# Row maxima of the scores handed to the softmax in two halves of the heads, with a new table of times

## The chip, the cores and the metric

The kernel runs on one core of one Trainium2 chip. The metric is device time in microseconds (us), the median of several executions. The core's engines run on their own instruction streams and meet through semaphores: TensorE (PE; PEld is its weight load), VectorE (DVE), ScalarE (ACT), GpSimd (POOL) and SyncE (SP), which here issues every DMA.

## The reference, cut to what matters

Four cross attention layers follow one another, each on the output of the one before. There are 8 samples of 256 tokens and 64 context rows, with 256 features. Layer 0 has 32 query heads on 8 key heads and an additive mask. Layers 1 and 2 have 16 heads and attend over 320 keys (256 tokens and 64 context rows); layer 3 has 16 heads, 64 keys and a norm ahead. Layers 1 to 3 end in an MLP of 1024 hidden features.

```
scores = einsum('bkgld,bksd->bkgls', q, k) * scale + mask      # layer 0
attn   = softmax(scores, axis=-1)
out    = einsum('bkgls,bksd->bkgld', attn, v) @ Wo + bo
x      = norm(out + hidden_state) * gamma + beta
# layers 1 to 3, the last part
out = gelu(norm(attn_out) @ w1 + b1) @ w2 + b2 + residual
```

## The kernel before, in words

Each (layer, sample) pair passes four stages. A loads tokens, makes queries and keys, splits them into bf16 terms, writes these to DRAM and loads them back as the "stack" (`stacks`), whose partitions hold the terms of the products, a mask row (96) and two rows for the negated maximum (97 and 98). S multiplies stack by stack, one token block of 128 at a time (`scores`, L694), and DVE takes each row's maximum (`maximum`, L1110; in layer 0 after a mask addition, L1103). O computes the scores again, transposed (`scores_t`, L721 and L727), with rows 97 and 98 of the stack in the product, so that the maximum is subtracted by it; ACT takes the exponential and PE multiplies by the values (`values`, L751). M divides, projects, adds, normalises and runs the MLP.

Between S and O lies a chain that this text calls the hand-over: DVE negates the maxima and takes a bf16 high and low part (`peaks_terms`, L1116 and L1119), PE turns them so that heads lie on partitions (`peaks_turn`, L706), DVE copies them out of PSUM (`peaks_out`, L1129), and SP sends them to rows 97 and 98 of the stack (`peaks_load`, L1458). In the code before, every step takes all heads: one pass after the last score of the sample, two DMAs, one for the high and one for the low part.

Four samples are in work at once: while O works on sample k, S works on k+1, A on k+2 and M on k-1. What each engine runs next is fixed: `TIMES` gives each step of a sample a time in each kind of layer (three columns: layer 0, layers 1 and 2, layer 3), `timetable` lists the steps of a sample at these times, repeated steps at a pitch named with a "+", and `whole_order` sorts all steps of all samples by them. The times are only keys for the sort. Each engine then runs its own steps in that order, whatever they wait for. The scores of S use two PSUM banks in turn (ring S0), and so do the turned maxima; a bank is free again when DVE has read it (`wait_free`).

## Time and profile before

| | |
|---|---|
| median of 3 runs | 1432.31 us (1430.03 to 1433.28) |
| the profiled execution's own time | 1441.92 us |
| its span, first to last instruction | 1440.1 us |
| mean granted clock of TensorE | 0.842 |
| busy: PE, DVE, ACT, POOL | 80%, 63%, 38%, 31% |

The page divides the span into 40 slices of 36 us. Layer 0 fills about 60 to 350 us, layers 1 and 2 about 350 to 1130 us, and layer 3 the rest. A sample takes some 37.7 us in layer 0, 41.7 us in layers 1 and 2, and 36.2 us in layer 3. A row of a timeline has start and length in us, engine, line, operation, output and input, a count, and in brackets how long the engine had been idle and what ended the idling.

### The profile page before, as it was taken

The page shows a single profiled execution, that of the slowest core. Times are in us where ns is not written, and L with a number is a line of the kernel's source. Part 1 is how long each engine was busy: PE and PEld are TensorE (multiplying, and loading weights), DVE is VectorE, ACT ScalarE, POOL GpSimd, SP SyncE. Part 2 cuts the span into 40 slices and gives each one's busy share as a digit, 9 for nine tenths or more (in the row PEclk, how much of TensorE's full clock was granted, in tenths as well). Part 3 has the DMA queues.
Part 4 walks back from the last instruction along what each step waited for, and adds up shares of the span by engine and source line. Part 5 has one row for each costly group of instructions (what it writes and reads, how often), then busy time and mean ns, then how long its engine had stood idle before and what let it go on. Part 6 is the DMA issues. An engine that isn't in the chain of part 4 may idle for free. (4 is left out here: it accounts for less than half of the span.)

```text
span 1440.1 us, 26185 instructions
## 1 busy us (share of the span) xinstructions
PE 1149.1 (80%) x9520; PEld 861.0 (60%) x9520; DVE 911.2 (63%) x2609; ACT 550.7 (38%) x1090; POOL 449.0 (31%) x443
## 2 busy tenths in 40 slices
PE   1266666676687999999999899999898878888775
PEld 1234444453455777776777677777677666666554
DVE  1368877776767656667566756665865676666432
ACT  5022222221234444664445545455444323333221
POOL 2011111131114432433334533332333453333222
PEclk9986666665777989999899989999989878888877
DMA  2433333334524454334553445532423332223100
GB/s 58 64 60 65 62 60 64 63 72 85 107 56 114 96 99 77 83 76 92 93 107 68 110 88 99 100 64 60 99 67 73 88 85 63 62 61 71 24 17 22
DMA packets 101352, 107.03 MB, mean 74 GB/s; under 512 B 22104, under 2 KB 90856, under 8 KB 97000
## 3 DMA queue, kind: packets, MB, share of 16 engines
q1 hardware_dynamic: 101224, 105.35, 35.5%
q8 instruction: 77, 1.26, 0.4%
q14 instruction: 51, 0.42, 0.1%
HBM read 74.82 MB, written 29.83 MB: 73 GB/s over the span
## 5 line engine op out<-in xcount | busy, mean ns | idle before, releaser
L1110 DVE TENSOR_REDUCE peak<-bank 128x1 f32<-128x320 f32 (+1 forms) x544 | 262.9, 497 | 197.2 <-PE bank L694 194.0
L694 PE MATMUL bank<-stacks 97*128 97x64 bf16 (+1 forms) x1280 | 209.8, 264 | 102.5 <-DMA stacks<-k_terms 51.7
L694 PEld LDWEIGHTS bank<-stacks 97*128 97x128 bf16 x1280 | 84.9, 109 | 196.5 <-DMA stacks<-k_terms 56.1
L960 ACT ACTIVATE p_lat<-bank 128x512 f32<-128x512 f32 x256 | 148.3, 601 | 116.3 <-PE bank L727 114.0
L1331 POOL TENSOR_TENSOR h_t_lo<-h_full,h_t_hi 128x512 fp32r<-128x512 f32 x96 | 123.5, 1287 | 95.0 <-DVE h_t_hi L1209 95.0
L1261 POOL TENSOR_TENSOR c_t_lo<-c_raw,c_t_hi 128x256 fp32r<-128x256 f32 x32 | 23.3, 728 | 388.8 <-DVE c_t_hi L977 388.8
L590 PE MATMUL bank<-w_hi,h_t_hi 128*128 128x256 f32 x384 | 118.3, 308 | 11.5 <-POOL h_t_lo L1331 11.3
L751 PE MATMUL bank<-p_ctx,va_ctx 128*32 128x256 f32 x1280 | 118.2, 446 | 11.1 <-DVE o_t L1147 10.7
L721 PE MATMUL bank<-stacks 99*64 99x256 bf16 x640 | 81.9, 357 | 52.0 <-DMA stacks<-peak_t 51.9
L590 PE MATMUL bank<-y_t_hi,w_hi 128*128 128x256 f32 x384 | 118.3, 308 | 3.8 <-POOL y_t_lo L1325 3.5
L727 PE MATMUL bank<-stacks 99*128 99x256 bf16 x512 | 105.3, 298 | 8.3 <-ACT p_lat L960 4.8
L591 PE MATMUL bank<-y_t_lo,w_hi 128*128 128x256 f32 x384 | 110.0, 286 | 0.0
L592 PE MATMUL bank<-y_t_hi,w_lo 128*128 128x256 f32 x384 | 109.5, 285 | 0.0
L908 ACT ACTIVATE va_ctx<-bank 64x128 f32<-64x128 f32 x64 | 17.4, 271 | 239.4 <-PE bank L592 238.6
L591 PE MATMUL bank<-w_lo,h_t_hi 128*128 128x256 f32 x384 | 107.7, 280 | 0.0
L592 PE MATMUL bank<-w_hi,h_t_lo 128*128 128x256 f32 x384 | 107.6, 280 | 0.0
L933 ACT ACTIVATE h_full<-bank,col 128x256 f32<-128x256 f32 x192 | 79.9, 472 | 65.0 <-PE bank L592 52.0
L916 ACT ACTIVATE o_full<-bank,col 128x256 f32<-128x256 f32 x64 | 26.9, 471 | 199.2 <-PE bank L621 199.2
L590 PEld LDWEIGHTS bank<-w_hi,h_t_hi 128*128 128x128 f32 x384 | 72.9, 190 | 19.7 <-issue 16.9
L721 PEld LDWEIGHTS bank<-stacks 99*64 99x64 bf16 x640 | 28.7, 129 | 91.2 <-DMA stacks<-peak_t 56.4
L590 PEld LDWEIGHTS bank<-y_t_hi,w_hi 128*128 128x128 f32 x384 | 75.4, 196 | 12.6 <-issue 8.6
L1138 DVE TENSOR_TENSOR p_lat<-bank,p_lat 128x512 f32<-128x512 f32 x64 | 42.8, 685 | 57.6 <-PE bank L721 53.5
(132 smaller groups left out, 2986.3 us busy)
## 6 DMA issues: line engine op xcount, KB each, us to landing
stacks<-k_terms SPq DMA_DIRECT2D x96, 160.0 KB
q_terms<-q_term SPq DMA_DIRECT2D x192, 64.0 KB
stacks<-q_terms SPq DMA_DIRECT2D x32, 384.0 KB
w_raw<-in_w SPq DMA_DIRECT2D x38, 256.0 KB, 3.4
stacks<-q_terms SPq DMA_DIRECT2D x32, 256.0 KB
k_terms<-k_term SPq DMA_DIRECT2D x96, 80.0 KB
x_in<-y_out SPq DMA_DIRECT2D x24, 256.0 KB, 4.9
xc<-x_in SPq DMA_DIRECT2D x24, 256.0 KB, 4.2
```

Of the source, the lines that this page charges most:

```text
L590: pe.matmul(dst, a[0], b[0], start=first, stop=False)
L591: pe.matmul(dst, a[0], b[1], start=False, stop=False)
L592: return pe.matmul(dst, a[1], b[0], start=False, stop=last)
L694: last = pe.matmul(tile(S0, n)[:, i * cfg.keys:(i + 1) * cfg.keys], stack_q(s)[0:KS, h0 + i, t * P:(t + 1) * P], stack_k(s)[0:KS, (h0 + i) ...
L721: last = pe.matmul(tile(T0, n)[half:half + SC, i // 2 * S:(i // 2 + 1) * S], stack_k(s)[0:KST, h * cfg.kvheads // cfg.heads, cfg.c0:cfg.c0 ...
L727: last = pe.matmul(tile(T0, n)[:, t * S:(t + 1) * S], stack_k(s)[0:KST, h, t * P:(t + 1) * P], stack_q(s)[0:KST, h, :], start=True, stop=True)
L751: last = pe.matmul(tile(O0, g)[VW * i:VW * (i + 1), 0:S], a, b, start=(t == 0), stop=(t == parts - 1), tile_position=(0, VW * i))
L933: act.activation(h_full[:, n % 2, i, :], tile(M0, cfg.m_h + n)[:, i * S:(i + 1) * S], ACT.Gelu_apprx_tanh, bias=column(cfg, "b1", 2 * n + ...
L960: act.activation(dst.rearrange("p a s -> p (a s)"), src, ACT.Exp).then_inc(exp_done, 1)
L1110: dve.tensor_reduce(peak[:, t, h0:h0 + cfg.spu], src, AX.X, ALU.max).then_inc(peak_done, 1)
L1138: dve.tensor_tensor(st_tmp[:, g % 2, :, :], tile(T0, g)[:, :].rearrange("p (a s) -> p a s", a=2), mk[s.par][:, :].unsqueeze(1).to_broadcas ...
L1331: pool.tensor_tensor(h_t[1][:, 2 * n:2 * n + 2, :], h_full[:, n % 2, :, :], h_t[0][:, 2 * n:2 * n + 2, :].bitcast(F32), ALU.subtract)\
```

## The change

The hand-over is done twice for each sample, for the first and for the second half of the heads. `score_at` reorders the scores so that both token blocks of the first half of the heads come first; then one use of a bank of the ring is given to the first half's turned maxima (`neg_use(0)`), and the scores of the second half take the uses behind it (`score_use`). Each half has its own tile `peak_t`, its own semaphore `max_loaded` and one DMA, which writes rows 97 and 98 together. `scores_t` waits for the first half at its first use and for the second half at the middle one. All the times of `TIMES` are new.

```diff
@@
+    def score_use(self, n):
+        return n + (n >= self.neg_use(0))
+    def neg_use(self, half):
+        return self.s_uses + 1 if half else self.s_uses // 2 + (2 if self.latent else 1)
@@ TIMES, some of its lines
-    "A q.term":        ( 15.859,  14.430,  20.890),
+    "A q.term":        ( 14.357,  13.983,  20.335),
-    "S neg":           ( 34.663,  32.784,  29.190),
+    "S neg":           ( 15.675,  15.671,  13.077),
+    "S neg+":          ( 14.457,  15.801,  16.291),
-    "M norm":          ( 12.943,   8.944,   8.781),
+    "M norm":          ( 21.451,   9.470,   9.398),
@@ timetable
-    chain("S", "neg", "neg.turn", "neg.out", "neg.load")
+    for unit in ("neg", "neg.turn", "neg.out", "neg.load"):
+        repeat("S", unit, 2, "neg")
@@
+        def score_at(cfg, n):
+            per = cfg.s_uses // 4
+            return n // per % 2, n // (2 * per) * cfg.half + n % per * cfg.spu
+        def turned_peaks(cfg, half):
+            return tile(S0, cfg.neg_use(half))[:, :].bitcast(BF16)[0:cfg.heads, 0:S]
@@ PE
-            def peaks_turn(s, _):
+            def peaks_turn(s, half):
+                use = cfg.neg_use(half)
+                wait_free(pe, s, S0, use)
+                pe.wait_ge(neg_done, after(neg_done, s, half + 1))
                 for t in range(QT):
-                    wait_free(pe, s, S0, cfg.s_uses + t)
-                    pe.wait_ge(neg_done, after(neg_done, s, t + 1))
-                    for a in range(2):
-                        last = pe.transpose(tile(S0, cfg.s_uses + t)[:, :].bitcast(BF16)[0:cfg.heads, a * P:(a + 1) * P],
-                                            neg_peak[:, t, a, 0:cfg.heads], ident16[:, :])
-                    last.then_inc(bank_full[slot(S0, cfg.s_uses + t)], 1)
+                    last = pe.transpose(turned_peaks(cfg, half)[:, t * P:(t + 1) * P],
+                                        neg_peak[:, half, t, 0:cfg.heads], ident16[:, :])
+                last.then_inc(bank_full[slot(S0, use)], 1)
@@ scores_t
-                if n == 0:
-                    pe.wait_ge(max_loaded[s.par], after(max_loaded[s.par], s, ALL))
+                if n % (cfg.st_uses // 2) == 0:
+                    loaded = max_loaded[n // (cfg.st_uses // 2)][s.par]
+                    pe.wait_ge(loaded, after(loaded, s, ALL))
@@ DVE
+            def peaks_terms(s, half):
+                dve.wait_ge(peak_done, after(peak_done, s, cfg.s_uses // 2 * (half + 1)))
+                heads = slice(half * cfg.half, (half + 1) * cfg.half)
+                hi, lo = neg_peak[:, half, :, 0:cfg.half], neg_peak[:, half, :, cfg.half:cfg.heads]
+                dve.tensor_scalar(hi, peak[:, :, heads], -1.0, None, ALU.mult).then_inc(neg_h, 1)
...
+                dve.tensor_copy(peak_t[half][0:cfg.heads, :], turned_peaks(cfg, half)).then_inc(peak_t_ready, 1)
@@ SP
-                sp.wait_ge(peak_t_ready, after(peak_t_ready, s, ALL))
-                for a in range(2):
-                    sp.dma_start(stack_q(s)[MAX_ROW + a:MAX_ROW + a + 1, :, :],
-                                 peak_t[0:cfg.heads, a, :, :].rearrange("h t q -> h (t q)")).then_inc(max_loaded[s.par], 16)
+                sp.wait_ge(peak_t_ready, after(peak_t_ready, s, half + 1))
+                heads = slice(half * cfg.half, (half + 1) * cfg.half)
+                sp.dma_start(stack_q(s)[MAX_ROW:MAX_ROW + 2, heads, :], peak_t[half][0:cfg.heads, :])\
+                    .then_inc(max_loaded[half][s.par], 16)
```

The order of instructions follows from the table. The first place is PE's stream in layer 0, from the last values product of a sample to the first transposed scores of the next. Before (`bank0` and `bank1` are the ring of S, L706 is the turn of the maxima, L761 the turn of the outputs for the division, L721 the transposed scores):

```order
L751 MATMUL bank4<-p_ctx,va_ctx1 32x256 x8
L694 MATMUL bank1<-stacks0 128x64 x8
L694 MATMUL bank0<-stacks0 128x64 x8
L694 MATMUL bank1<-stacks0 128x64 x8
L590 MATMUL bank5<-w_hi,c_t_hi 128x64
...
L592 MATMUL bank5<-w_hi,c_t_lo 128x64
L706 MATMUL bank0<-ident16,neg_peak 32x128 x2
L706 MATMUL bank1<-ident16,neg_peak 32x128 x2
L761 MATMUL bank6<-ident,o_t 128x128 x4
```

In the changed kernel the line numbers are 21 or 22 higher (L773 values, L715 scores, L727 the turn of the maxima, L611 to L613 the products of the context's values, L783 the turn of the outputs):

```order
L773 MATMUL bank4<-p_ctx,va_ctx1 32x256 x4
L727 MATMUL bank1<-ident16,neg_peak 32x128 x2
L773 MATMUL bank4<-p_ctx,va_ctx1 32x256 x4
L715 MATMUL bank0<-stacks0 128x64 x8
L715 MATMUL bank1<-stacks0 128x64 x8
L715 MATMUL bank0<-stacks0 128x64 x8
L727 MATMUL bank1<-ident16,neg_peak 32x128 x2
L611 MATMUL bank5<-w_hi,c_t_hi 128x64
...
L613 MATMUL bank5<-w_hi,c_t_lo 128x64
L783 MATMUL bank6<-ident,o_t 128x128 x4
```

The first half's turn now stands ahead of the last three scores, and the six products of the context's values stand behind the second half's turn, where they stood ahead of the only one.

The second place is DVE's stream in layer 0 at the end of the hand-over. Before (L1190 and L1198 multiply by gamma and add beta for the sample that leaves, L1155 and L1160 divide, L1138 adds the mask to the transposed scores):

```order
L1110 TENSOR_REDUCE peak<-p_lat 128x8
L1116 TENSOR_SCALAR neg_peak<-peak 128x32 x2
L1119 SCALAR_TENSOR_TENSOR neg_peak<-peak,neg_peak 128x32 x2
L1190 TENSOR_TENSOR att<-o_tok,row 128x256 x2
L1129 COPY peak_t<-bank 32x2x128 x2
L1155 RECIPROCAL o_rec<-bank 128x8 x2
L1160 TENSOR_TENSOR o_tok<-bank,o_rec 128x2x32 x2
L1155 RECIPROCAL o_rec<-bank 128x8 x2
L1160 TENSOR_TENSOR o_tok<-bank,o_rec 128x2x32 x2
L1198 TENSOR_TENSOR y_out<-att,row 128x256 x2
```

After (L1059 to L1070 are steps of the norm, L1151 the copy of the turned maxima, L1211 gamma, L1219 beta, L1176 and L1181 the division):

```order
L1132 TENSOR_REDUCE peak<-p_lat 128x8
L1059 SCALAR_TENSOR_TENSOR nw_M<-nw_M 128x2
L1139 TENSOR_SCALAR neg_peak<-peak 128x2x16
L1141 SCALAR_TENSOR_TENSOR neg_peak<-peak,neg_peak 128x2x16
L1061 TENSOR_TENSOR nw_M<-nw_M 128x2
L1063 SCALAR_TENSOR_TENSOR nw_M<-nw_M 128x2
L1070 TENSOR_SCALAR o_tok<-att,mv_M,nw_M 128x256 x2
L1151 COPY peak_t<-bank 32x256
L1211 TENSOR_TENSOR att<-o_tok,row 128x256 x2
L1219 TENSOR_TENSOR y_out<-att,row 128x256 x2
L1176 RECIPROCAL o_rec<-bank 128x8 x2
```

Gamma and beta now both stand ahead of the first division, and the norm's steps, which before ran while the outputs of O came in, have moved behind them, among the last maxima.

The third place is SP's queue in layer 0. Before (L1446 and L1451 load the stack of the sample two ahead, L1458 sends the maxima, L1464 stores the result, L1369 loads the context, L1378 and L1364 load tokens):

```order
L1446 DMA stacks1<-q_terms0 24x8192
L1446 DMA stacks1<-q_terms0 16x8192
L1446 DMA stacks1<-q_terms0 8x8192
L1451 DMA stacks1<-k_terms0 8x512 x6
L1458 DMA stacks0<-peak_t 1x32x256 x2
L1464 DMA x_in1<-y_out0 128x2x256
L1369 DMA c_raw<-in_ctx_t 128x128
L1378 DMA xr<-in_x 128x2x256
L1364 DMA xc<-in_x 128x2x256
```

After (L1427 stores the query terms, L1479 sends a half of the maxima, L1472 loads the key terms):

```order
L1427 DMA q_terms0<-q_term 16x8x256 x6
L1479 DMA stacks0<-peak_t0 2x16x256
L1390 DMA c_raw<-in_ctx_t 128x128
L1445 DMA p_lat<-in_mask_q 128x2x64
...
L1472 DMA stacks1<-k_terms0 8x512 x6
L1399 DMA xr<-in_x 128x2x256
L1479 DMA stacks0<-peak_t1 2x16x256
L1485 DMA x_in1<-y_out0 128x2x256
L1385 DMA xc<-in_x 128x2x256
```

The first half goes out ahead of the loads of the next stack, the second half behind them and behind one token load.

## Rows read from the trace of the kernel before

**Rows 1.** The page: busy time by engine; granted clock in 40 slices.

```profile
PE 1149.1 (80%) x9520; PEld 861.0 (60%) x9520; DVE 911.2 (63%) x2609; ACT 550.7 (38%) x1090; POOL 449.0 (31%) x443
...
PEclk9986666665777989999899989999989878888877
```

**Rows 2.** PE's waits from 60 to 350 us (layer 0): total, times, longest.

```profile
PE bank L721 <- DMA stacks<-peak_t: 47.2, 8, 10.8
PE bank L694 <- DVE p_lat L1103: 25.5, 14, 6.4
PE bank L706 <- DVE neg_peak L1119: 19.1, 8, 4.0
```

**Rows 3.** Stretches: length; busy PE, PEld, DVE, ACT, POOL (count); PE clock; DMA.

```profile
184.30:222.00 37.70, 25.45 (x224) 15.97 (x224) 28.90 (x83) 8.04 (x18) 5.25 (x7) 0.64 0.34 62
...
577.00:619.00 42.00, 40.51 (x370) 31.21 (x370) 28.44 (x86) 22.86 (x46) 15.28 (x14) 1.00 0.42 91
```

**Rows 4.** PE's timeline in layer 0, one hand-over.

```profile
170.99 0.40 PE L590 MATMUL bank<-w_hi,c_t_hi 128*128 128x64 f32 x1
...
172.06 0.40 PE L592 MATMUL bank<-w_hi,c_t_lo 128*128 128x64 f32 x1
174.54 0.59 PE L706 MATMUL bank<-ident,neg_peak 128*32 128x128 bf16 x4 [2.08 <-DVE neg_peak L1119]
175.06 3.45 PE L761 MATMUL bank<-ident,o_t 128*128 128x128 f32 x16
184.35 1.06 PE L721 MATMUL bank<-stacks 99*64 99x256 bf16 x8 [5.84 <-DMA stacks<-peak_t]
...
190.23 0.64 PE L721 MATMUL bank<-stacks 99*64 99x256 bf16 x4
```

**Rows 5.** DVE's timeline over the same hand-over.

```profile
174.42 0.75 DVE L1190 TENSOR_TENSOR att<-o_tok,row 128x256 f32<-128x256 f32 x2
175.09 0.47 DVE L1129 COPY peak_t<-bank 32x256 bf16<-32x256 bf16 x2
176.21 0.28 DVE L1155 RECIPROCAL o_rec<-bank 128x8 f32<-128x8 f32 x2 [0.66 <-PE bank L761]
...
177.65 0.75 DVE L1198 TENSOR_TENSOR y_out<-att,row 128x256 f32<-128x256 f32 x2
...
185.03 1.29 DVE L1138 TENSOR_TENSOR p_lat<-bank,p_lat 128x512 f32<-128x512 f32 x2 [5.48 <-PE bank L721]
```

**Rows 6.** SP's timeline over the same hand-over.

```profile
172.34 1.98 SPq L1451 DMA_DIRECT2D stacks<-k_terms  x6
175.59 1.22 SPq L1458 DMA_DIRECT2D stacks<-peak_t  x2
```

**Rows 7.** The line L1458 from 60 to 350 us: landing times of its DMAs.

```profile
DMA to landing us min/median/max: 4.6/7.2/9.0
```

**Rows 8.** The page's DMA queues: packets, MB, share of 16 engines.

```profile
q1 hardware_dynamic: 101224, 105.35, 35.5%
```

**Rows 9.** PE's waits from 350 to 1150 us (layers 1 and 2).

```profile
PE bank L694 <- DMA stacks<-k_terms: 25.0, 15, 5.4
```

**Rows 10.** PE's waits from 1150 to 1440 us (layer 3).

```profile
PE bank L721 <- DMA stacks<-peak_t: 4.7, 4, 2.8
```

**Rows 11.** PE's timeline in layer 1, where the next stack lands.

```profile
577.26 0.45 PE L694 MATMUL bank<-stacks 97*128 97x320 bf16 x2 [1.14 <-DMA stacks<-k_terms]
```

**Rows 12.** DVE's timeline in layer 1, around the first query term.

```profile
592.25 0.49 DVE L1110 TENSOR_REDUCE peak<-bank 128x1 f32<-128x320 f32 x1 [0.87 <-PE bank L694]
...
592.73 0.42 DVE L1073 CAST q_term<-x_full 128x512 bf16<-128x512 f32 x1
593.07 0.61 DVE L1046 TENSOR_SCALAR o_tok<-att,nw_M 128x256 f32<-128x256 f32 x2
```

**Rows 13.** PE's timeline in layer 3, where a sample's transposed scores begin.

```profile
1227.88 0.41 PE L694 MATMUL bank<-stacks 97*128 97x64 bf16 x8 [1.88 <-DMA stacks<-k_terms]
...
1231.66 0.55 PE L590 MATMUL bank<-w_hi,o_f_hi 128*128 128x256 f32 x1 [1.81 <-POOL o_f_lo L1308]
```

More of the change, by code:

```diff
@@ L80, in __init__ @@
         self.s_uses = QT * heads // self.spu
+        self.half = heads // 2
         self.st_uses = self.st_group * self.groups
@@ L166 @@
-    "O st+":           (  2.657,   0.803,   0.010),
-    "O mask":          ( -0.584,  34.954,  41.710),
-    "O exp":           (  0.732,   3.542,   5.682),
-    "O values":        (  4.333,   8.013,  13.724),
-    "O out":           (  5.850,  10.739,  16.543),
-    "M again":         (-11.901,   2.435, -32.627),
-    "M residual":      (  6.451,   5.587,  -1.919),
-    "M divide.turn":   ( -7.782, -23.994,  -9.378),
-    "M divide.turn+":  (  0.472,   1.398,   0.628),
-    "M divide":        (-19.651, -16.576,  -3.941),
@@ new lines @@
+    "S neg.turn":      ( 16.255,  16.654,  14.648),
+    "S neg.out":       ( 17.547,  17.607,  16.589),
+    "S neg.load":      ( 20.959,  60.980,  19.791),
+    "O group+":        (  1.978,   4.095,   3.538),
+    "O st":            ( -2.774,   3.033,   7.384),
+    "O st+":           (  4.016,   0.812,   0.541),
+    "O mask":          ( -0.647,  51.180,  19.551),
+    "O exp":           (  0.274,   3.572,   7.727),
+    "O values":        (  3.364,   8.345,  13.712),
+    "O out":           (  4.944,  11.187,  14.705),
@@ new lines @@
+    "M again":         (-31.527,   1.380, -37.469),
+    "M residual":      ( 14.118,   5.481,  -7.039),
+    "M divide.turn":   ( -5.809, -23.232,  -9.775),
+    "M divide.turn+":  (  0.457,   1.090,   0.010),
+    "M divide":        (-12.505,  -3.650, -18.634),
+    "M back":          (  1.006,   0.719,  -5.758),
+    "M back.act":      (  2.126,  -7.636,  -9.370),
+    "M back.hi":       (  3.400,   3.780,  -5.559),
+    "M back.lo":       (  3.581,   4.421,   2.210),
+    "M proj":          (  9.290,   5.833,   8.944),
@@ new lines @@
+    "M proj.out":      ( 12.080,   7.340,   8.924),
+    "M residual2":     (  7.789,  -0.167,  12.068),
+    "M norm":          ( 21.451,   9.470,   9.398),
+    "M norm+":         (  0.730,   0.296,   0.344),
+    "M norm.turn":     (-14.066,  14.500,  14.891),
+    "M norm.act":      ( 74.259,  15.746,  17.833),
+    "M norm.hi":       ( 49.876,  16.301,  19.138),
+    "M norm.lo":       (-66.291,  14.197,  13.533),
+    "M mlp1":          ( 84.541,  20.179,  21.872),
+    "M mlp1+":         (  0.538,   0.876,   2.121),
@@ L200 @@
+    "M mlp1.act":      ( 75.058,  32.975,  35.859),
+    "M mlp1.hi":       ( 61.247,  22.498,  26.305),
+    "M mlp1.lo":       ( 43.529,  20.760,  44.518),
+    "M mlp2":          (124.808,  24.358,  45.069),
+    "M mlp2+":         (  1.076,   1.538,   0.562),
+    "M mlp2.out":      ( 94.761,  41.678,  35.373),
+    "M store":         ( 61.401,  70.149,  31.028),
+    "M gamma":         ( 47.776, -24.455,  27.808),
+    "M beta":          ( 48.219,  18.061, 104.706),
 }
@@ L412, in program @@
         peak = sb("peak", [P, QT, H_MAX])
-        neg_peak = sb("neg_peak", [P, QT, 2, H_MAX], BF16)
-        peak_t = sb("peak_t", [H_MAX, 2, QT, P], BF16)
+        neg_peak = sb("neg_peak", [P, 2, QT, H_MAX], BF16)
+        peak_t = [sb(f"peak_t{i}", [H_MAX, S], BF16) for i in range(2)]
         o_t = sb("o_t", [P, H_MAX // 4, S])
@@ L1094, in maximum @@
                 cfg = s.cfg
[L1095 to L1097 removed]
+                t, h0 = score_at(cfg, n)
+                use = cfg.score_use(n)
+                wait_full(dve, s, S0, use)
                 if cfg.mask == "add":
```

151 lines of the change are left out of this document (57 added, 94 removed).

## The prediction

> **What bounds the kernel now.** I read the page first: PE is busy 80% of the span, DVE 63%, and PE's clock falls below full in the first quarter of the run and again at the end [rows 1]. The average hides two kinds of sample. The view by stretches separates them [rows 3]. A sample of layer 1 keeps PE busy 40.51 of 42.0 us at full clock, so there PE itself is the bound, and nothing that shortens another engine's chain can give more than some 1.5 us a sample. A sample of layer 0 takes 37.7 us, in which PE is busy 25.45 us and DVE 28.90 us. Neither fills the sample; its length is set by waits that stop both.
>
> PE's waits in layer 0 name the largest: 47.2 us in eight waits for the DMA that brings the maxima into the stack, one for each sample, the longest 10.8 us at the first sample [rows 2]. The two next entries, 25.5 us for the masked scores and 19.1 us for the negated maxima, are PE waiting while DVE works without a gap; they are DVE's own length and not idle time that an earlier hand-over removes.
>
> The timelines show what happens in one hand-over. The turn of the maxima begins at 174.54, the divisions' turns fill PE until 178.51, and then PE is idle until 184.35 [rows 4]. DVE copies the turned maxima at 175.09, works off the divisions and is idle for 5.48 us before the first mask addition [rows 5]. SP issues the two DMAs at 175.59, just behind the loads of another stack, which ended at 174.32 [rows 6], and the landing takes 4.6 to 9.0 us, 7.2 in the median [rows 7]. During this PE and DVE both stand still, so it is true length.
>
> **Part 1: layer 0, seven samples in steady state.** The first half is negated and sent before the last three scores, many us before it is needed. The first four of the eight transposed scores need it alone. So PE no longer waits after the divisions. What has to be ready is only the second half, at the fifth transposed score, which begins 190.23 - 184.35 = 5.9 us behind the first [rows 4]. The waits of the seven samples after the first are 47.2 - 10.8 = 36.4 us, 5.2 each [rows 2].
>
> From this three things go back. First, PE's path from the turn to the first transposed score. Before, PE ended the divisions' turns at 178.51. The six products of the context's values, 170.99 to 172.46, 1.5 us [rows 4], lay ahead of the turn, under DVE's maxima; now they lie behind it. A turn of two instead of four transposes gives back half of 0.59, 0.3 us [rows 4]. So the first division's turn, and with it the first division on DVE (before at 176.21, for which DVE waited 0.66 us), comes 1.2 us later, at 177.4. By then DVE has done one copy and gamma and beta of 0.75 us each [rows 5], some 1.8 us from 174.8 on, so they are hidden; if PE were not late, they would cost 0.8 us themselves. The first transposed score stands at 178.51 + 1.2 = 179.7 instead of 184.35. Since that is less than the whole 5.84 us, the price is 1.2 us. Second, the norm's steps are no longer spread over the phase in which DVE now and then waited for PE, but stand among the last maxima, where DVE is the bound. Its total work does not change; what can be lost lies between 0 and what DVE idles in a sample outside the wait, 37.7 - 28.9 - 5.5 = 3.3 us [rows 3, 5]. I take 0.8, nearer the lower end, since each step that enters the last phase leaves the first. Third, negations and copies: their number and size per sample stay the same (four short operations and two copies), at no cost. Net 5.2 - 1.2 - 0.8 = 3.2 us a sample, 22 us for seven.
>
> **Part 2: the first sample of layer 0.** Its 10.8 us wait is not removed: the second half still leaves after the last score. PE can run at most the first four transposed scores with what lies between, 5.9 us. I take 4 us.
>
> **Does the second half arrive?** Before, 184.35 - 175.56 = 8.8 us pass from the end of the copies to the first use [rows 4, 5]. One DMA instead of two saves one issue, 1.22 / 2 = 0.6 us [rows 6]: 8.2 us. Now the copy ends at about 175.1 on that clock, and the fifth transposed score begins at 179.7 + 5.9 = 185.6, 10.5 us behind. The half arrives, with 2.3 us to spare. The stack loads end their issue some us before it instead of just before, since the query terms are made earlier on DVE; that helps by an amount that I don't count. But the DMA writes two rows of 16 pieces instead of one row of 32, and it may be spread over fewer engines. A packet takes 0.355 x 16 x 1440.1 / 101224 = 0.081 us on average [rows 8]. All 32 in a row would be 2.6 us, 0.3 us more than there is to spare.
>
> The Trainium skill (DMA: Bandwidth & Descriptors, Why a DMA increments its semaphore by 16 and not by 1) says that the number of engines is the largest up to 16 that divides the slowest dimension of both patterns: 32 heads gave 16 engines, two rows give 2. By that an engine has 16 packets instead of 2, an estimate of 1.1 us more, and the second half would still arrive in time; no row here shows a two-row DMA.
>
> **Part 3: layers 1 and 2, 16 samples.** The wait for the maxima does not occur there. The only steady wait is that for the next stack, 25.0 us in 15 waits [rows 9], 1.14 us in the sample shown [rows 11]. The query terms' steps have moved slightly: the first term no longer stands behind the maximum that waits 0.87 us for PE and takes 0.49, but behind the last norm step of 0.61 us [rows 12], so it is made some 0.5 us earlier, and SP's stores and loads with it. The bounds are 0 and 25 us; I take 0.5 x 16 = 8 us. The first half's turn is a new wait of PE within the scores. Behind it stand all later scores and the MLP. DVE has 42.0 - 28.4 = 13.6 us without work in such a sample [rows 3] and so keeps up with PE there; I price the wait at nothing. What it costs if DVE is late is the last rival.
>
> **Part 4: layer 3.** Its four waits for the maxima, 4.7 us [rows 10], go, since the first half has left long before. The turn back of the outputs now stands ahead of the score that waits 1.88 us for the stack, which lets the projection, now 1.81 us late, begin earlier [rows 13]; but a token load is put ahead of the stack's load on SP, and one more negation into the norm's chain. These two directions I count as equal. 5 us, between 0 and 4.7 + 8 x 1.2 = 14.
>
> **Sum.** 22 + 4 + 8 + 5 = 39 us. The profiled execution took 1441.92 us, 1.82 over its span, and it is 9.6 us slower than the median of 1432.31. The durations are those of the profile; the differences I subtract from the median: 1432 - 39 = 1393 us. A measurement of this kernel can tell about 0.2%, 3 us, from no change.
>
> **Rivals.**
> *The second half comes late* (0.20). The spread over few engines and stack loads still in flight use up the 2.3 us. Each us over it costs 1 us in eight samples. At the longest landing of 9.0 instead of 7.2 plus 2.6 us of serial packets the excess is 4.4 - 2.3 = 2.1 us, 17 us in all; the middle of that gives 1401, the end 1410. For it speaks the width of the landing times, against it the earlier stack loads.
>
> *The clock gives more* (0.16). In a sample of layer 0 PE had a mean granted clock of 0.64, in layer 1, where it has no gap, 1.00 [rows 3], the two levels being 1.2 and 2.4 GHz. If the removed gap lets PE run at the upper level at the start of a sample, waits of DVE for PE shrink too. The floor is DVE's 28.9 us: at most 37.7 - 28.9 = 8.8 us a sample for seven, 5.9 for the first, 13 from parts 3 and 4: 81 us, 1352. Half of what is between gives 1372. The Trainium skill (TensorE: Matmul & The Clock Gate, Part 1) has throttled as the default and activity as what releases it, which would favour this; only a trace of the change can show it.
>
> *No difference* (0.04). The order of the first phase of layer 0 stretches by what the wait gave, because DVE's 3.3 us are all lost and the divisions too: 1430.
>
> *Slower* (0.08). In layers 1 and 2 PE stops at the first half's turn, in the middle of the scores, until DVE has negated, and the next score for the same bank stops until DVE has copied. The price of such a stop is in layer 0 2.08 us [rows 4]; two of them in 16 samples are 67 us, against 39 of gain: 1393 + 67 = 1460. It decides from 39 / 16 = 2.4 us a sample on. Against it speaks DVE's idle time of 13.6 us.
>
> **How the numbers follow.** The forecast (0.52) covers 1382 to 1404. With the late half it reaches 1410, and with half of the clock case 1372, so 1368 to 1416 leaves out the rest of the clock case and the last two rivals, about 0.2. Faster: 0.52 + 0.20 + 0.16 = 0.88; same 0.04; slower 0.08.
>
> **What would show it.** PE's wait for `peak_t` in layer 0 falls from 47.2 us to under 10, a sample there from 37.7 to about 34.5 us, with DVE busy as before at 28.9. A wait of the fifth transposed score shows the late half. Samples of layers 1 and 2 stay within 1 us of 41.7. The prediction is wrong if layer 0 keeps its length although the wait is gone (then DVE's order took it), or if PE waits for `neg_peak` or for a bank in layers 1 and 2.

## The result, and the profile after

The changed kernel takes 1393.22 us in the median of 4 runs (1390.02 to 1402.34), the kernel before on the same chip 1431.17 us (1429.30 to 1433.28). The ratio is 0.9745, with a 95% interval from 0.9695 to 0.9794. The profiled execution took 1391.68 us, with a span of 1389.9 us and a mean granted clock of 0.855. An execution more than 1.5% above the fastest of its kernel in a job counts as slow and stays out of the ratios, which in the last job below leaves out five of the eleven executions of the kernel before (its median there is 1430.3 us without them and 1439.6 with them), and one in each of two other sets.

The forecast was 1393.0 us, but the parts of its sum were not right: too much for layer 0, far too little for layers 1 and 2. The page of the changed kernel, busy time by engine and granted clock in 40 slices, answers to [rows 1]:

```profile
PE 1121.7 (81%) x9520; PEld 838.6 (60%) x9520; DVE 929.3 (67%) x2609; ACT 552.3 (40%) x1090; POOL 452.2 (33%) x443
...
PEclk9756766676788999999899999999998777787877
```

PE is busy 27.4 us less with as many instructions (a matmul at the lower clock lasts longer: eight of L773 take 1.08 us at 214.93 us, at a granted clock of 0.50, and 0.64 us in a kernel below, at 1.00), DVE 18.1 us more. In the middle, slices 14 to 30, the clock now has 9 except in one.

PE's waits from 60 to 350 us answer to [rows 2]:

```profile
PE bank L727 <- DVE neg_peak L1141: 41.9, 15, 5.5
PE bank L715 <- DMA stacks<-k_terms: 24.7, 7, 8.9
PE bank L715 <- DVE p_lat L1125: 13.1, 8, 4.6
PE bank L773 <- DVE o_t L1168: 10.5, 16, 0.9
PE bank L743 <- DMA stacks<-peak_t: 2.9, 1, 2.9
```

The wait for the maxima's DMA is gone except once, at the step from layer 0 to layer 1. Two others have grown: 24.7 us for the key terms of the stack, a wait that the view of before does not have in this stretch, and 41.9 instead of 19.1 us for the negated maxima. PE's timeline shows where they stand in one hand-over, as [rows 4] did before:

```profile
203.59 0.37 PE L727 MATMUL bank<-ident,neg_peak 128*32 128x128 bf16 x2 [4.89 <-DVE neg_peak L1141]
...
205.20 3.45 PE L783 MATMUL bank<-ident,o_t 128*128 128x128 f32 x16
208.58 0.63 PE L743 MATMUL bank<-stacks 99*64 99x256 bf16 x8
212.49 0.61 PE L715 MATMUL bank<-stacks 97*128 97x64 bf16 x8 [3.28 <-DMA stacks<-k_terms]
...
213.94 1.06 PE L743 MATMUL bank<-stacks 99*64 99x256 bf16 x8
...
217.18 0.64 PE L743 MATMUL bank<-stacks 99*64 99x256 bf16 x4
```

The first two transposed scores (eight matmuls of L743) follow the divisions' turns without a wait, as predicted. The next instruction is score 0 of the next sample, and it stops for 3.28 us until that sample's stack is there. SP's timeline of the same stretch answers to [rows 6]:

```profile
200.51 1.20 SPq L1467 DMA_DIRECT2D stacks<-q_terms  x3
201.76 1.98 SPq L1472 DMA_DIRECT2D stacks<-k_terms  x6
203.78 0.40 SPq L1399 DMA_DIRECT2D xr<-in_x  x1
204.70 0.71 SPq L1479 DMA_DIRECT2D stacks<-peak_t  x1
```

The loads of the next stack end their issue at 203.74 and release PE at 212.49, 8.7 us later. Before, they ended it at 174.32 and PE went on at 184.35 [rows 4, 6], 10.0 us later, but under the name of `peak_t`, whose DMA stood right behind them. A sample of layer 0 and one of layer 1 by windows answer to [rows 3]:

```profile
206.16:242.54 36.38, 24.50 (x226) 15.42 (x225) 29.81 (x83) 8.02 (x18) 5.20 (x7) 0.69 0.39 68
578.00:619.00 41.00, 39.32 (x363) 30.46 (x362) 28.67 (x84) 22.70 (x46) 15.32 (x15) 1.00 0.44 86
```

In layer 0 DVE is busy 29.81 us of 36.38, where it was 28.90 of 37.70; in layer 1 PE is the bound as before.

**Where the time came from.** Each sample ends in one store (`y_out` in SP's timeline), and the starts of the stores cut the span into parts. Before and after, with a second profiled run of each kernel:

| us | before | before_again | after | after_again |
|---|---|---|---|---|
| first store | 141.5 | 137.8 | 136.4 | 137.1 |
| fifth store | 291.4 | 290.8 | 277.1 | 281.0 |
| eighth store, the end of layer 0 | 432.9 | 433.5 | 413.1 | 416.9 |
| from there to the first store of layer 3 | 755.4 | 755.6 | 726.1 | 729.6 |
| from there to the end of the span | 251.8 | 249.0 | 250.7 | 253.1 |
| span | 1440.1 | 1438.1 | 1389.9 | 1399.6 |

By these pairs layer 0 gave 17 to 20 us, layers 1 and 2 gave 26 to 29, layer 3 nothing. The spans differ by 50.2 and 38.5 us, the medians by 38: the profiled executions lie above their medians (both of the kernel before, and after_again) or below (after), so a part is known to a few us only.

### The profile page after: what moved, and what is told of

Its sections match the earlier page's. It is cut to its first block and busy times, and to the rows that moved or that the text cites. A ratio compares the mean times of both kernels' runs of the same rounds, so it can differ in the third digit from the quotient of the medians.

```text
span 1389.9 us, 26249 instructions
## 1 busy us (share of the span) xinstructions
PE 1121.7 (81%) x9520; PEld 838.6 (60%) x9520; DVE 929.3 (67%) x2609; ACT 552.3 (40%) x1090; POOL 452.2 (33%) x443
## 5 line engine op out<-in xcount | busy, mean ns | idle before, releaser
L715 PE MATMUL bank<-stacks 97*128 97x64 bf16 (+1 forms) x1280 | 202.9, 260 | 96.9 <-DMA stacks<-k_terms 60.6
L715 PEld LDWEIGHTS bank<-stacks 97*128 97x128 bf16 x1280 | 83.3, 108 | 177.8 <-DMA stacks<-k_terms 66.8
L773 PE MATMUL bank<-p_ctx,va_ctx 128*32 128x256 f32 x1280 | 120.2, 453 | 10.7 <-DVE o_t L1168 10.5
L611 PE MATMUL bank<-w_hi,h_t_hi 128*128 128x256 f32 x384 | 118.1, 308 | 5.2 <-POOL h_t_lo L1352 4.7
L611 PE MATMUL bank<-y_t_hi,w_hi 128*128 128x256 f32 x384 | 116.7, 304 | 4.2 <-POOL y_t_lo L1346 4.2
L613 PE MATMUL bank<-y_t_hi,w_lo 128*128 128x256 f32 x384 | 108.4, 282 | 0.0
L613 PE MATMUL bank<-w_hi,h_t_lo 128*128 128x256 f32 x384 | 107.8, 281 | 0.0
L1168 DVE COPY o_t<-bank 128x256 f32<-128x256 f32 x160 | 66.9, 418 | 37.8 <-PE bank L773 37.5
L611 PEld LDWEIGHTS bank<-y_t_hi,w_hi 128*128 128x128 f32 x384 | 74.5, 194 | 11.0 <-issue 9.6
L1230 DVE CAST h_t_hi<-h_full 128x512 fp32r<-128x512 f32 x96 | 59.8, 624 | 30.6 <-ACT h_full L955 29.9
L611 PEld LDWEIGHTS bank<-w_hi,h_t_hi 128*128 128x128 f32 x384 | 72.7, 189 | 11.0 <-issue 7.8
L743 PE MATMUL bank<-stacks 99*64 99x256 bf16 x640 | 76.9, 338 | 2.9 <-DMA stacks<-peak_t 2.9
L1346 POOL TENSOR_TENSOR y_t_lo<-o_full,y_t_hi 128x512 fp32r<-128x512 f32 x24 | 30.6, 1274 | 141.6 <-DVE y_t_hi L1225 141.6
```

What stands on the lines that cost most here:

```text
L611: pe.matmul(dst, a[0], b[0], start=first, stop=False)
L613: return pe.matmul(dst, a[1], b[0], start=False, stop=last)
L715: last = pe.matmul(tile(S0, use)[:, i * cfg.keys:(i + 1) * cfg.keys], stack_q(s)[0:KS, h0 + i, t * P:(t + 1) * P], stack_k(s)[0:KS, (h0 + ...
L743: last = pe.matmul(tile(T0, n)[half:half + SC, i // 2 * S:(i // 2 + 1) * S], stack_k(s)[0:KST, h * cfg.kvheads // cfg.heads, cfg.c0:cfg.c0 ...
L773: last = pe.matmul(tile(O0, g)[VW * i:VW * (i + 1), 0:S], a, b, start=(t == 0), stop=(t == parts - 1), tile_position=(0, VW * i))
L1168: dve.tensor_copy(o_t[:, g, :], tile(O0, g)[:, 0:S]).then_inc(o_t_ready, 1)
```

## The experiments

Every ratio is to the kernel before, run on the same chip in the same job; the medians of the executions that the ratios take were 1432.3 us in the first four experiments, 1435.5 in the next four and 1430.3 in the last four. The changed kernel itself was run again in the first of these jobs only, so later comparisons with it go across jobs.

**The two kernels again.** No edit; they are to show how much a profile differs from run to run.

> The kernel before, unchanged, profiled again, because the first profile of it was 0.7% longer than its median. Theory A (the change works in layer 0 as forecast, and in layers 1 and 2 it works through fewer stretches at the lower PE clock): in this profile layers 1 and 2 (from the store of the last sample of layer 0 to that of layer 2) still take at least 12 us longer than in the changed kernel's profile, where they took 684.7 us, with samples of 46 us at half clock among those of 41.7. Rival B (the gain seen in layers 1 and 2 is only the first profile's own bad luck): they take within 5 us of the changed kernel's.

> The changed kernel, unchanged, profiled again, to see how much of its stages' lengths repeats. Both theories: layer 0's stores up to the fifth at the same times within 3 us (277.1 us), with PE waiting 20 to 30 us for stacks<-k_terms there; layers 1 and 2 differ by up to 10 us, as a clock that falls or does not fall makes samples of 46 or 41.5 us.

They took 1439.88 and 1401.38 us, one run each. Their parts are in the table above. From the eighth store to the last one of layer 2 before_again takes 723.1 us and after_again 689.2, against 722.7 and 684.7 in the first pair: theory A holds, and the gain there is not one profile's luck. The fifth store of after_again, 3.9 us later, missed its 3 us narrowly; the wait for the key terms, 26.8 us, came as expected. A difference below some 4 us in one part of one profile says nothing.

**Halves without the new table, and the new table without halves.** The first keeps the changed code and gives it the old times; the first half of the hand-over is put by hand behind its last score:

```diff
-    for unit in ("neg", "neg.turn", "neg.out", "neg.load"):
-        repeat("S", unit, 2, "neg")
+    for unit, first in FIRST_HALF.items():
+        put("S", unit, 0, first[TABLE[cfg.n]])
+        put("S", unit, 1)
+FIRST_HALF = {"neg": (15.2, 15.1, 13.5), "neg.turn": (16.5, 16.0, 14.5),
+              "neg.out": (17.4, 18.1, 15.5), "neg.load": (25.0, 25.0, 16.2)}
```

The second is the kernel before with all times of the changed one, the hand-over at the second half's place (in layers 1 and 2 its DMA at the first half's place in SP's queue):

```diff
-    "S neg":           ( 34.663,  32.784,  29.190),
-    "S neg.turn":      ( 28.985,  30.797,  31.258),
+    "S neg":           ( 30.132,  31.472,  29.368),
+    "S neg.turn":      ( 30.712,  32.455,  30.939),
```

> The hand-over in halves, but with the old table of times: the second half's steps stand where the only ones stood, the first half's steps right behind the maxima that they need. Theory A (halves give layer 0, table gives layers 1 and 2): 1432 - 25 = about 1405 us; PE's wait for peak_t in layer 0 under 10 us, the stack's wait in layers 1 and 2 and their stretches at the lower clock as before. Rival C (the halves alone give all, the table only fits the new steps in): 1393 within 5 us. Rival D (the halves need the table; the first half's turn stops PE or DVE when the rest isn't moved): 1425 or more.

> The kernel before with the new table of times: one hand-over for all heads, at the second half's times (the DMA in layers 1 and 2 at the first half's place on SP). Theory A: layer 0 waits for peak_t as before, 5 us a sample, and has the new table's later norms, so it gains nothing there or loses 5 us; layers 1 and 2 keep their gain of 10 to 20 us: 1415 to 1425. Rival C (the table only fits the new steps in): 1432 or more.

Halves with the old table: 1459.97 us (6 runs), ratio 1.0173 [1.0124, 1.0223], slower than before. The new table without halves: 1403.16 us (6 runs), ratio 0.9794 [0.9743, 0.9845]. PE's waits from 60 to 350 us, halves with the old table:

```profile
PE bank L719 <- DMA stacks<-k_terms: 39.6, 7, 10.0
PE bank L719 <- DVE p_lat L1129: 25.6, 14, 5.5
PE bank L731 <- DVE neg_peak L1145: 17.9, 8, 3.9
...
PE bank L747 <- DMA stacks<-peak_t: 3.9, 1, 3.9
```

The same, the new table without halves:

```profile
PE bank L721 <- DMA stacks<-peak_t: 39.4, 8, 9.6
PE bank L706 <- DVE neg_peak L1119: 37.4, 8, 5.8
```

Where before PE waited 47.2 us for the maxima [rows 2], the first kernel waits 39.6 us for the key terms, and layer 0 ends at 433.4 us as before (432.9). The wait even ends at the same time: 184.35 us in [rows 4], and here, two transposed scores further on in PE's stream,

```profile
184.24 0.61 PE L719 MATMUL bank<-stacks 97*128 97x64 bf16 x8 [4.33 <-DMA stacks<-k_terms]
```

The three waits before it end at 72.5, 110.4 and 147.1 us, where they ended at 72.3, 110.1 and 146.6. The halves did what they were made for and removed no time. Outside layer 0 they cost: PE waits 11.5 us in 15 pieces for DVE's copy of the first half from 350 to 1150 us, and from the end of layer 0 to the first store of layer 3 it is 778.5 us, 23 more than before. Rival D came true, theory A did not.

The second kernel has the gain of layers 1 and 2 in full (718.5 us), and its layer 0 ends at 418.3 us, 14.6 earlier than before, although PE still waits 39.4 us for the maxima. So most of the gain of layer 0 is the new order's too, which theory A had at nothing. Its profile is of the fastest of its six executions (1388.81 us), so its parts are some us too good. How the order shortens layer 0 is not shown. PE's granted clock from 131 to 290 us goes with it: 0.64 and 0.62 in the two profiles before and 0.62 with the halves alone, 0.70 with the table alone and 0.68 in both profiles after.

**The stack's loads made light.** In both kernels the later copies of the terms are loaded for one head only, from the third sample of each layer on, so that about half of the bytes of the stack's loads are left out (in a sample of layer 0, 816 KB become some 420; the scores then lack these terms, and the output is not the reference's):

```diff
                 for first, n in Q_RUNS:
+                    h = 1 if first and s.k >= 2 else cfg.heads
-                    sp.dma_start(stack_q(s)[dh * first:dh * (first + n), :, :].rearrange("p h s -> p (h s)"),
-                                 terms[0:n * dh, :]).then_inc(loaded, 16)
+                    sp.dma_start(stack_q(s)[dh * first:dh * (first + n), 0:h, :].rearrange("p h s -> p (h s)"),
+                                 terms[0:n * dh, 0:h * S]).then_inc(loaded, 16)
```

and the same with `h = 1 if i >= 3 and s.k >= 2` for the key terms.

> The kernel before, and from the third sample of each layer on the loads of the stack carry less: of the second and third query run and of the last three key terms only the first head, so part of the terms in the stack is not this sample's. All DMAs stay, with fewer bytes. Theory E (what PE waits for in layer 0 is the draining of the big stack loads, behind which the maxima's DMA lies; in layers 1 and 2 the same drain makes PE wait 1 to 2 us for k_terms, and from about 1.5 us on the clock falls for 10 us, which costs 4.7 us a sample): PE's wait for peak_t in the later samples of layer 0 falls from 5.3 to under 2 us without any halves, the k_terms waits in layers 1 and 2 fall below 5 us in all but the first sample, no half-clock stretches in steady samples: 1360 to 1390 us. Rival F (the landing of 7 us is the small DMA's own): layer 0's wait stays at 5 us and the total within 1% of before.

> The changed kernel with the same lighter stack loads as before_light (same terms left out). Theory E: its k_terms waits in layer 0, 22 us before the fifth store, nearly vanish, too; only now the halves show what the hand-over itself is worth, 1 to 3 us a sample of layer 0: 1350 to 1375 us. Rival F: 1393 less at most 5 us.

The kernel before with light loads takes 1368.99 us (4 runs), ratio 0.9543 [0.9489, 0.9597]; the changed one 1358.80 us (4 runs), ratio 0.9492 [0.9451, 0.9534]. The landing of the maxima's DMA in the first, where [rows 7] gave 4.6, 7.2 and 9.0:

```profile
DMA to landing us min/median/max: 2.2/2.4/8.9
```

The DMA itself is unchanged, and with little ahead of it it lands in 2.4 instead of 7.2 us. PE's waits from 60 to 350 us in the same kernel:

```profile
PE bank L694 <- DVE p_lat L1103: 26.3, 14, 6.4
PE bank L706 <- DVE neg_peak L1119: 18.5, 8, 4.0
...
PE bank L721 <- DMA stacks<-peak_t: 15.7, 3, 10.8
```

Of the 47.2 us there are 15.7 left, 10.8 of them in the first sample, whose loads are whole. Without any halves the first three samples behind the first store of layer 0 take 30.3 to 30.5 us and the fourth 33.5. With halves and the new table all four take 31.2 to 31.6, and layer 0 ends at the same time in both, 393.6 and 393.9 us. So nearly all of the wait was the draining of the big loads, and once they are light the halves and their order are worth nothing in layer 0, where after_light was to show 1 to 3 us a sample. In the wait and in both medians theory E came true, and rival F did not. A sample is 7 us shorter, more than the 5.2 us of wait; PE's granted clock from 131 to 290 us is 0.80 instead of 0.64. Layers 1 and 2 gain as well, with the old table: 729.1 us to the first store of layer 3 instead of 755.4. The changed kernel with light loads has 720.0 there, so of the table's 29 us 9 are left. The wait for key terms from 350 to 1150 us is down from 25.0 [rows 9] to:

```profile
PE bank L694 <- DMA stacks<-k_terms: 6.1, 5, 2.4
```

**Columns of the table.** The first of these kernels is the one before with the new times in the column of layers 1 and 2 alone; the second is the changed one with the old times in the column of layer 3; a third, run later, is the one before with the new times in both these columns, and the old ones in that of layer 0.

```diff
@@ before_new_col1, one of its lines
-    "A q.term":        ( 15.859,  14.430,  20.890),
+    "A q.term":        ( 15.859,  13.983,  20.890),
@@ after_old_col2, one of its lines
-    "A q.term":        ( 14.357,  13.983,  20.335),
+    "A q.term":        ( 14.357,  13.983,  20.890),
@@ whole_new_12, one of its lines
-    "A q.term":        ( 15.859,  14.430,  20.890),
+    "A q.term":        ( 15.859,  13.983,  20.335),
```

> The kernel before with the new table's column for layers 1 and 2 only, one hand-over. Theory G (that column gives most of the gain: the stack's wait there gets shorter and the clock stays up): layers 1 and 2 fall from 723 to about 685 us, layer 0 and 3 as before: 1395 to 1402 us. Rival H (the gain in layers 1 and 2 needs the new layer 0, which hands over to it): 1420 or more.

> The changed kernel with the old table's column for layer 3, its first half's steps right behind the maxima that they need. Theory (the new column for layer 3 costs 8 us there, as the profiles show 289 against 280 us): 1385 us, layer 3 at 280. Rival (layer 3's length comes from its place behind the new layers 1 and 2): 1393 within 3 us.

> The kernel before (one hand-over for all heads) with the new times in the columns of layers 1 and 2 and of layer 3, the old times in layer 0. Theory A: the gain outside layer 0 comes from the new table of these columns, through shorter waits for the stack's key terms and a clock that stays at 2.4 GHz. Then layers 1 and 2 take 680 to 700 us by the stores, layer 0 stays at 425 to 433, and the median is 1403 to 1418, that is some 10 us above the whole new table with undivided hand-over (1403.2) at most 15. Theory B: column 0 matters for layers 1 and 2 too, through what overlaps at the transition. Then it is like column 1 alone, 1417 to 1425.

| | median us (runs) | ratio, 95% | end of layer 0 | to first store of layer 3 | to the end |
|---|---|---|---|---|---|
| before_new_col1 | 1419.06 (9) | 0.9898 [0.9858, 0.9939] | 425.1 | 742.9 | 249.9 |
| after_old_col2 | 1403.10 (6) | 0.9797 [0.9755, 0.9839] | 423.3 | 740.8 | 249.6 |
| whole_new_12 | 1411.83 (6) | 0.9882 [0.9808, 0.9957] | 428.1 | 723.5 | 249.8 |

The new times of layers 1 and 2 give 12.5 us there, and with those of layer 3 it is 32 us in the profile of whole_new_12. That profile is of the fastest of its six executions (1403.25 us); by the ratio the whole kernel gained only 17 us. The stretch to the first store of layer 3 already holds stages A and S of layer 3's samples, so both columns act in it. What follows takes 250 us with either column. Theory G, that one column carries the gain, was too strong: 1419 us came against 1395 to 1402. whole_new_12 came as its theory A had it in all three numbers (682.2 us by the stores, 428.1, 1411.83), yet its ratio and that of the first of these kernels can't be told apart. For after_old_col2 both expectations missed, 1385 and 1393 within 3 us. That undoing the column of layer 3 costs anything (7 us by the ratios) is not certain, since the intervals of after_old_col2 and of the changed kernel overlap (0.9755, 0.9794).

**Layer 0: score 0 later, norm back.** Two edits of the changed kernel, alone and together:

```diff
@@ score_later
-    "S score":         ( -0.342,  -0.321,   3.332),
-    "S score+":        (  3.862,   0.962,   7.349),
-    "S max":           (  2.260,   0.828,   5.045),
+    "S score":         (  3.300,  -0.321,   3.332),
+    "S score+":        (  3.350,   0.962,   7.349),
+    "S max":           (  5.400,   0.828,   5.045),
@@ norm_back
-    "M norm":          ( 21.451,   9.470,   9.398),
-    "M norm+":         (  0.730,   0.296,   0.344),
+    "M norm":          ( 12.943,   9.470,   9.398),
+    "M norm+":         (  0.653,   0.296,   0.344),
```

> The changed kernel with the scores of layer 0 about one transposed score later in the table: score 0 of the next sample now stands behind the fourth transposed score of the running one, where it stood behind the second. Theory A: what is left of the old wait is the stack's loads still draining when score 0 wants them (k_terms, 21.9 us in 6 waits in layer 0). Then k_terms in layer 0 falls below 8 us. If nothing else is bound to it, layer 0 ends 10 to 15 us earlier and the median is 1380 to 1386. Theory B: DVE's chain sets the length and PE's wait is only where its spare time shows. Then k_terms falls just the same, but the waits for neg_peak or p_lat take it up, the stores of layer 0 stay within 3 us of 277 and 413, and the median stays 1390 to 1403.

> The changed kernel with only the time of the norm of layer 0 put back (12.9 and 0.653 instead of 21.5 and 0.730), so that its steps on DVE run while the outputs come in and not among the last maxima. Theory A: the norm's steps among the last maxima are what lengthens the wait for neg_peak from 2.1 to 2.5 us a sample to 4.9. Then neg_peak in layer 0 falls from 36 to about 20 us, but as long as the stack's loads drain behind it, k_terms grows by most of that: median 1388 to 1398. Theory B (the loads do not limit): layer 0 gains the whole 1 to 2 us a sample, median 1378 to 1386.

> Both edits of the two runs before together: scores of layer 0 later, norm of layer 0 back. If the two limits stand one behind the other (DVE's last maxima, then the draining loads), only this one gains what neither gives alone: samples of layer 0 near 31 to 33 us as in the kernels with lighter loads, layer 0 12 to 20 us shorter, median 1373 to 1381. If DVE's total work or the scores' order sets the sample, the median stays above 1387.

| | median us (6 runs) | ratio, 95% | sample of layer 0, first to fifth store | end of layer 0 | to first store of layer 3 |
|---|---|---|---|---|---|
| after, as shown | 1393.22 (4 runs) | 0.9745 [0.9695, 0.9794] | 35.2 | 413.1 | 726.1 |
| score_later | 1390.99 | 0.9728 [0.9662, 0.9795] | 33.1 | 403.9 | 738.2 |
| norm_back | 1411.91 | 0.9883 [0.9818, 0.9949] | 37.3 | 427.0 | 737.3 |
| later_and_back | 1392.06 | 0.9738 [0.9673, 0.9803] | 33.4 | 409.3 | 732.0 |

PE's waits from 60 to 350 us in score_later:

```profile
PE bank L727 <- DVE neg_peak L1141: 51.0, 15, 5.6
PE bank L715 <- DVE p_lat L1125: 15.8, 14, 2.4
...
PE bank L715 <- DMA stacks<-k_terms: 8.1, 2, 6.1
```

With score 0 one step later the wait for the key terms shrinks from 24.7 to 8.1 us, and a sample from 35.2 to 33.1 us (36.0 in after_again). Layer 0 ends 9.2 us earlier, so some half of the 16.6 us was true length; the wait for the negated maxima took up 9.1 us (41.9 to 51.0). Theory A was right on the wait and theory B in part. In each sample now PE waits for DVE, which in this stretch is busy 29.68 of 32.91 us:

```profile
205.93:238.84 32.91, 22.02 (x226) 14.13 (x225) 29.68 (x83) 8.00 (x18) 5.21 (x7) 0.76 0.39 73
```

The median didn't follow. Layer 0 is 9 us shorter than in the changed kernel, and the profiled execution gives it back in layers 1 and 2, whose times in the table are the same: there it waits 20.1 us for the key terms (15.4 in the changed kernel) and is 78 us at 1.2 GHz (57; how this is counted stands below). Why the key terms come later there is open. Neither this kernel nor the two together can be told from the changed one, and the 1373 to 1381 us expected of both edits was missed.

norm_back was the surprise. The wait for the negated maxima fell less than expected, to 37.6 us, that for the key terms rose to 27.8, and the kernel is 1.4% slower than the changed one by the ratios; neither theory had its median. The intervals only just miss each other (0.9794, 0.9818) and come from two jobs, but in one job it took 1405 to 1419 us where score_later took 1381 to 1395 and later_and_back 1390 to 1394. So with the norm early the later score 0 is worth some 20 us, and with score 0 later the norm's place is worth nothing (1390.99 and 1392.06). PE's waits there from 60 to 350 us:

```profile
PE bank L727 <- DVE neg_peak L1141: 37.6, 15, 4.5
PE bank L715 <- DMA stacks<-k_terms: 27.8, 7, 9.6
```

With the norm early, score 0 goes on 10.0 us behind the second half's turn (213.67 to 223.64 us in its timeline); in the changed kernel it is 8.9 (203.59 to 212.49). The loads end their issue 0.6 us behind the turn instead of 0.15 us, and from there to the release of PE it is 9.4 us instead of 8.7. So the late norm goes with loads that leave 0.5 us earlier against the turn; with the longer landing that is 1.1 of the 2.1 us a sample. What makes the landing longer, and the rest, are open. The granted clock from 131 to 290 us is back at 0.63 too.

## Why the prediction came out right

The number came out right by luck: two errors, one too high and one too low, cancel.

**Part 1, layer 0, 22 us: the step failed, and what gain there is came another way.** The step is "During this PE and DVE both stand still, so it is true length", and from it "So PE no longer waits after the divisions". The idle time was there, but its cause was read wrongly. [Rows 6] showed it already: the big loads end their issue 1.3 us before the small DMA begins, and all but 2.4 of the 7.2 us of landing were theirs, as the light loads show. Removing a wait for the last transfer in a queue does nothing when an instruction close behind waits for the ones ahead of it. Score 0 stood there, and halves_old_table shows the whole wait under the new name. What the changed kernel gained in seven samples, 2.3 us each between the first and the fifth store (37.5 to 35.2) and 1.8 in the last three, comes with the new order of layer 0: the new table alone has 36.1 us a sample, the halves alone 38.3, and the second pair of profiles 38.3 before and 36.0 after. That the halves add anything to the new order there is not shown. It makes 14.7 us of the 22 (15.9 in the second pair). The price of 1.2 us for the products behind the turn was right: from the turn to the end of the divisions' turns it is 5.1 us after (203.59 to 208.65) and 4.0 before.

**The norm among the last maxima, 0.8 us.** Mis-sized, in place and in sign. The wait for the negated maxima rose from 2.08 us in the sample shown [rows 4] to 4.89, but to put the norm back made the kernel slower. It delays the turn and goes with loads that leave earlier against it, and that the second was worth more is what norm_back suggests; it is not shown.

**Part 2, the first sample, 4 us.** The first store is 5.1 us earlier in the profile compared, 0.7 in the second pair. PE's wait in that sample, 10.8 us before, is 8.9 us for the key terms after. Not refuted, not shown.

**Does the second half arrive?** Yes, and the rival with 0.20 was wrong. In score_later, where the fifth transposed score follows the turn soonest, the second half's DMA ends its issue at 205.19, and the fifth transposed score begins at 212.53 without a wait, 7.3 us behind it. PE's timeline there:

```profile
212.53 0.41 PE L743 MATMUL bank<-stacks 99*64 99x256 bf16 x4
```

So the DMA of two rows lands in less than 7.3 us behind big loads, where the old pair took 7.2 in the median. The loads did not leave "some us before it", though: they end their issue 1.0 us ahead of its own (203.74 and 204.70), 1.3 before. The Trainium skill (DMA: Bandwidth & Descriptors, Why a DMA increments its semaphore by 16 and not by 1) gives such a DMA two engines; no run here shows on how many it ran, and none shows a cost of it.

**Part 3, layers 1 and 2, 8 us: the wait fell as forecast, but the sum priced a wait at its length alone and left out the clock behind it.** It gave 26 to 29 us. The wait for the key terms fell from 25.0 [rows 9] to, from 350 to 1150 us after the change:

```profile
PE bank L715 <- DMA stacks<-k_terms: 15.4, 12, 5.3
```

That is 9.6 us, near the 8 forecast (whether by query terms made 0.5 us earlier is not shown). The rest, as far as the rows tell, is PE's clock. A sample of layer 1 before, from its start: PE's timeline and, in a second view, a stretch of it by windows beside the same stretch of the next sample:

```profile
531.39 0.45 PE L694 MATMUL bank<-stacks 97*128 97x320 bf16 x2 [1.64 <-DMA stacks<-k_terms]
```

```profile
532.00:544.00 12.00, 11.90 (x68) 8.95 (x69) 5.58 (x14) 6.58 (x13) 4.74 (x7) 0.57 0.08 28
577.00:589.00 12.00, 11.30 (x101) 8.03 (x102) 8.59 (x27) 8.56 (x16) 6.03 (x7) 1.00 0.18 57
```

After 1.64 us of waiting PE runs for some 10 us at the lower level, 1.2 GHz, busy 11.90 of 12.00 us, and does 68 matmuls where the next sample, after a wait of 1.14 us, does 101 at 2.4 GHz. The first takes 46.4 us, the second 41.9. The windows of 1 us over all 16 samples of layers 1 and 2 give:

| | samples with over 6 us at 1.2 GHz | us at 1.2 GHz |
|---|---|---|
| before | 10 of 16 | 115 |
| after | 4 of 16 | 57 |
| before_again | 11 of 16 | 122 |
| after_again | 4 of 16 | 67 |

The two samples above differ by 4.5 us, 0.5 of it the wait, so 10.2 us at 1.2 GHz cost 4.0 us. By that price 58 us less are worth an estimated 23 us, and with 9.6 us of waits 32; 26 to 29 came. The Trainium skill (TensorE: Matmul & The Clock Gate, Part 1) has activity release the clock and its lack throttle it; by that rule the trace agrees in kind. But how long a wait is too long isn't the same each time: before, three samples with a wait of 1.12, 1.17 and 1.21 us fell to 1.2 GHz for 6.8 us each and others with 1.14 and 1.22 did not, and in before_light one with 1.48 did not. The rival "The clock gives more" had this mechanism and looked for it in layer 0, where the clock of a sample went only from 0.64 [rows 3] to 0.69; most of the wait stayed there under another name. That the gain of layers 1 and 2 belongs to the new table and not to the halves is shown (718.5 and 723.5 us without halves; 778.5 with halves and old times). That it runs through the loads in the main is what the light kernels show: 20 of the table's 29 us are gone there, and before_light has 85 us at 1.2 GHz, 30 less than before, though theory E had none in its steady samples. Which lines of the table do it was not tried.

**The first half's turn as a new wait, priced at nothing.** Near enough for this table: PE waits 5.9 us for the negated maxima from 350 to 1150 us and 2.5 us for the copy, against 2.3 and none before; with the table alone it is 4.7 for the first. The prediction named such a wait as a sign that it is wrong, and at this size it was not. With the old order it is a cost, and the rival "Slower" came true there, at 1460 us. That this is the number that it gave is chance: it had two stops of 2 us in each sample, and of the 23 us of layers 1 and 2 the rows show 11.5 us for the copy, 5.6 for maxima at the turn and 4.9 more for key terms, against 6.5 less for maxima at the scores, with hardly more time at 1.2 GHz than before (121 and 115 us).

**Part 4, layer 3, 5 us.** It gave nothing. The stretch behind its first store takes 248 to 253 us in all kernels with whole loads. The waits for the maxima are gone there, but PE waits for the negated maxima instead, 7.7 us in eight waits from 1098 to 1355 us.

**The sum.** 26 forecast for layer 0 against 17 to 20, 8 against 26 to 29, 5 against 0. The errors cancel; the forecast was right in its number and wrong in where the gain comes from. Of the 38 us between the medians, the table without halves has 29 (by ratios, 1 - 0.9794 of 1431). That the halves give the last 7 to 10 is not shown, since the two intervals overlap (0.9743, 0.9794), and with light loads the intervals of the kernels with and without the change overlap too (0.9489, 0.9534). "About 0.2%, 3 us" was too narrow as well: the kernel before ranges from 1426.8 to 1446.7 us in one job, and the interval of the result is 0.5% to each side.

## What to carry to other kernels

When a small transfer's wait is long, look at what stands ahead of it in its queue, and at which instruction needs that: to split or hurry the small transfer only renames the wait. Where an engine is the bound at full clock, the price of a short wait ahead of it is not its length but what the clock does after it, so read the granted clock of the ten microseconds behind the wait before you price it. When a change brings a new order along, run the order alone and the idea alone.

## What the runs showed of the hardware

A DMA of 16 KB behind the stack's loads landed in 7.2 us in the median, with about half of their bytes left out in 2.4 us. A wait of PE of 1.1 to 1.7 us was followed, in some samples and not in others, by 7 to 10 us at 1.2 GHz, and such a sample took 44 to 47 instead of 42 us. It differs from run to run too: the kernel before, unchanged, ranged from 1418 to 1449 us over three jobs. Two kernels whose layer 0 was 4 and 9 us shorter had the median of the changed one; layers 1 and 2 took longer there, with the same times and instructions, with 68 and 78 us at 1.2 GHz instead of 57 and 18.6 and 20.1 us of waits for key terms instead of 15.4. What brings the key terms later is open.
